# Key stacks loaded from per-slot parts in DRAM, first query splits read from PSUM, zero matmuls between the first score steps

**Profiler page.** One profiled execution on the slowest core, in us unless ns is written; L12 is line 12 of the kernel. 1 busy time (PEld: TensorE's weight loads), 2 busy tenths in 40 slices (PEclk: granted clock), 3 DMA queues, 4 the chain that ended last, 5 costly groups with the idle time before them and its releaser, 6 DMA issues.

```text
span 177.3 us, 2682 instructions; the slowest of 8 cores (174.3 to 177.3 us)
## 1 busy us (share of the span) xinstructions
PE 143.9 (81%) x962; PEld 78.4 (44%) x962; DVE 94.7 (53%) x266; ACT 63.5 (36%) x125; POOL 35.3 (20%) x88
## 2 busy tenths in 40 slices
PE   7959998788299999998687878896999979898220
PEld 2645775454023443343342555454975632544110
DVE  1397596346167998846257253242784242156733
ACT  2149769316512997675100122111101102402320
POOL 0042548410224245310010100101611010010001
PEclk9995799999855999999999999999988888888755
DMA  6898111221000000000006994000000000000000
GB/s 158 257 285 304 44 63 55 52 85 63 23 0 2 0 4 0 0 4 0 0 0 224 316 308 205 0 0 0 0 0 4 0 0 0 0 0 4 2 0 15
DMA packets 2923, 10.96 MB, mean 62 GB/s; under 512 B 460, under 2 KB 1757, under 8 KB 2398
## 3 DMA queue, kind: packets, MB, share of 16 engines
q1 hardware_dynamic: 2478, 9.77, 17.0%
q10 hardware_dynamic: 432, 1.02, 2.1%
HBM read 10.33 MB, written 0.46 MB: 61 GB/s over the span
## 4 chain that ended last, share of the span: by engine, by line
PE 51%; DVE 14%; issue 13%; DMA 8%; ACT 6%; POOL 3%; SPq 2%; POOLq 0%; DVEq 0%; ACTq 0%
DMA kh_buf<-neg_dram 6%; PE bank L694 5%; PE bank L602 4%; PE bank L910 3%; PE bank L927 3%; PE bank L661 3%; PE act_ring L938 3%; PE act_ring L679 3%; PE act_ring L614 2%; PE bank L549 2%; SPq L453 2%; PE bank L514 2%; DVE maxB L1420 2%; DMA k_dram<-kh_buf 2%; POOL rstd L1776 2%
## 5 line engine op out<-in xcount | busy, mean ns | idle before, releaser
L514 PE MATMUL act_ring<-identb 128*128 128x512 bf16 x84 | 24.1, 405 | 0.0
L1420 DVE TENSOR_REDUCE maxB<-bank 128x1 f32<-128x512 f32 x32 | 19.9, 683 | 7.0 <-PE bank L661 6.8
L1776 POOL TENSOR_TENSOR rstd<-var_eps,minus_half 128x2 f32<-128x2 f32 x6 | 4.2, 697 | 64.9 <-DVE var_eps L1665 38.9
L1122 ACT ACTIVATE sp_buf<-sp_buf,neg_max 128x128 f32<-128x128 f32 (+1 forms) x32 | 12.0, 445 | 6.0 <-DVE neg_max L1399 5.9
L661 PE MATMUL bank<-kh_buf,qv_buf 64*128 64x512 bf16 x32 | 10.2, 444 | 4.6 <-DMA kh_buf<-neg_dram 3.3
L514 PEld LDWEIGHTS act_ring<-identb 128*128 128x128 bf16 x84 | 8.1, 103 | 8.5 <-issue 5.1
L514 PE MATMUL bank<-identb 128*128 128x512 bf16 x38 | 11.1, 431 | 0.0
L1391 DVE TENSOR_TENSOR sp_buf<-bank,rel_q 128x512 f32<-128x512 f32 x12 | 8.1, 684 | 3.0 <-PE bank L602 2.9
L679 PE MATMUL act_ring<-qB,kh_buf 64*128 64x256 bf16 x64 | 9.6, 270 | 0.0
L1399 DVE TENSOR_REDUCE neg_max<-sp_buf 128x2 f32<-128x512 f32 (+1 forms) x12 | 8.1, 678 | 2.5 <-POOL sp_buf L1783 2.5
L602 PE MATMUL bank<-big 32*128 32x128 f32 (+1 forms) x64 | 7.8, 375 | 2.0 <-DVE sp_buf L1391 2.0
(11 more groups left out here) (265 smaller groups left out, 263.5 us busy)
## 6 DMA issues: line engine op xcount, KB each, us to landing
big<-in_light_consts SPq DMA_DIRECT2D x1, 2596.5 KB, 12.0
early<-in_w_light SPq DMA_DIRECT2D x1, 1920.0 KB, 17.0
wr<-in_w_routed SPq DMA_DIRECT2D x1, 1281.0 KB, 15.8
early<-in_w_xattn SPq DMA_DIRECT2D x1, 837.5 KB, 8.7
cst<-in_consts ACTq DMA_DIRECT2D x1, 544.0 KB, 6.6
wf<-in_w_ffn SPq DMA_DIRECT2D x1, 520.0 KB, 13.3
we<-in_w_xa SPq DMA_DIRECT2D x1, 384.5 KB, 11.6
k_dram<-kh_buf SPq DMA_DIRECT2D x1, 384.0 KB, 3.3
```

What stands on the lines that cost most here:

```text
L514: mm(bank[:, 0:512].rearrange("p (k n) -> p k n", n=P), identb[:, :], identb[:, :].rearrange("p (o n) -> p o n", o=1).to_broadcast([P, 512 ...
L1122: last = nc.scalar.activation(probs[:, n % 4, k * keys:(k + 1) * keys], scores[:, n % NSC, k * keys:(k + 1) * keys], ACT.Exp, bias=neg_max ...
L1420: v.tensor_reduce(maxB[:, b, t, 2 * pair + i:2 * pair + i + 1], ps[:, :], AX.X, ALU.max)\
```

**Old kernel.**

| what | value |
|---|---|
| time, median of 3 runs | 178.87 us (178.54 to 179.07) |
| the profiled execution's own time | 179.24 us |
| its span, slowest core (6) | 177.3 us; the others 174.3 to 176.6 us |
| mean granted TensorE clock | 0.881 on core 6, 0.908 to 0.926 on cores 0 to 5 |
| PE / PEld / DVE / ACT / POOL busy | 143.9 / 78.4 / 94.7 / 63.5 / 35.3 us |
| the chain that ended last, by engine | PE 51%, DVE 14%, issue 13%, DMA 8%, ACT 6% |
| its largest single group | the load of the key stacks, named kh_buf<-neg_dram, 6% |
| L1420 maxima of stage B, 128x512 | 32 of 683 ns |
| L1476, L1430 on VectorE, each once for a pair | 0.42 and 0.28 us |

**Reference program.**

```python
def _L0_attn_ref(x, Wq, Wk, Wv, Wo, bo, rel_emb):      # block 1
    scores = jnp.einsum('bhqd,bhkd->bhqk', q, k) * rel_emb[clip(|i - j|, 0, 16)]
    attn = softmax(where(causal, -inf, scores) / sqrt(hd))
    return (attn @ v) @ Wo + bo
def _L0_xattn_ref(q, k, v, mask, Wq, bq, Wk, bk, Wv, bv, Wo, bo):   # block 2, k = v = ctx
    qh = (q @ Wq.T + bq).reshape(Bsz, Sq, H, D).transpose(0, 2, 1, 3)
    kh = (k @ Wk.T + bk).reshape(Bsz, Skv, H, D).transpose(0, 2, 1, 3)
    attn = jnp.einsum('bhqd,bhkd->bhqk', qh, kh) * scale
    attn = softmax(where(valid, attn, -inf))
    return (attn @ vh) @ Wo.T + bo
...
x = _layernorm(x + _L0_attn_ref(x, ...))
x = _layernorm(x + _L0_xattn_ref(x, ctx_1024, ctx_1024, mask_BxS2_ik0, ...))
x = _layernorm(x + _L0_ffn_ref(x, ...))       # routed tokens: attention and gated FFN
x = _layernorm(x + _L1_attn_ref(x, ...))      # lightning attention
x = _layernorm(x + _L1_xattn_ref(ctx_1024, ctx_1024, x, ...))
x = _layernorm(x + _L1_ffn_ref(x, ...))       # ternary weights, depthwise convolution
```

**Modification.** The parts of the keys lie in DRAM once for each of the six slots, with each part stored as soon as it is made (three stores instead of one, the first to three slots, the second to two, the third to one). The stacks then come back in four loads, each of 48 rows at even distances and 4 KB of each row, and the two mask rows are sent for ahead of the stores. The orders of the parts in the slots of query and key are exchanged. For the first three pairs of queries ScalarE takes the high part straight from PSUM, with bias and mask in a new column of constants, and VectorE takes the rest from PSUM too; for pair 0 VectorE also makes the middle part and the low part. The fourth query matmul moves behind the first scores. The mask work of VectorE stands ahead of stage A's steps instead of behind the fourth. 4, 5 and 3 matmuls of zeros (128x512 bf16) stand behind the first three score steps of stage A.

```diff
@@ -53,7 +53,7 @@
 PARTS = 3
-Q_PARTS, K_PARTS = (0, 0, 0, 1, 1, 2), (0, 1, 2, 0, 1, 0)
+Q_PARTS, K_PARTS = (0, 1, 2, 0, 1, 0), (0, 0, 0, 1, 1, 2)
...
@@ -189,7 +176,7 @@
         a_wq, a_wk, a_pick, a_wv, a_wo, a_bo = cut(wa, [P, P, HPG, P, P, P])
-        b_wq, b_wk, b_wv, b_wo, b_bo, b_bv, b_bq, b_bk, b_after = cut(wx, [HP * P] + [P] * 5 + [HP, 1, 2])
+        b_wq, b_wk, b_wv, b_wo, b_bo, b_bv, b_bq, b_bk, b_after, b_bq_after = cut(wx, [HP * P] + [P] * 5 + [HP, 1, 2, HP])
         c_router, c_wq, c_wk, c_wv, c_wo, c_w1, c_w2, c_w3, c_g1, c_g2 = cut(
@@ -263,7 +250,7 @@
-        k_dram = nc.dram_tensor("k_dram", (B, PARTS, 2 * HD, HP, SK), BF16, kind="Internal")
+        k_dram = nc.dram_tensor("k_dram", (SLOTS, HD, 2, HP, SK), BF16, kind="Internal")
         QBUF = 4
@@ -398,6 +385,8 @@
         Q_AHEAD = 3
+        FIRST_Q = 2 + 2 + PAIRS + 3
         B_STEPS = NPAIR + HP
@@ -410,7 +399,7 @@
         E_SCORES = [(2 * len(ROPE_GROUPS) + 4 * LKV + 2 + t) % 4 for t in range(2)]
-        STACK_DMAS = 2 * (len(part_runs(K_PARTS)) + 1)
+        STACK_DMAS = 2 + 4
@@ -443,17 +432,24 @@
             sp.wait_ge(spare_ready, 32)
-            sp.wait_ge(kq_parts_ready, 2)
-            sp.dma_start(bass.AP(k_dram, 0, [[SK, P], [P * SK, PARTS], [1, SK]]), kq_parts[0][:, :, :])\
-                .then_inc(parts_stored, 16)
-            sp.wait_ge(parts_stored, 16)
             for i in range(2):
-                for c, count, part, step in part_runs(K_PARTS):
-                    src = bass.AP(k_dram, (part * 2 + i) * HD * HP * SK, [[step * P * SK, count], [HP * SK, HD], [1, HP * SK]])
-                    sp.dma_start(kB[PR * i + c * HD:PR * i + (c + count) * HD, 0, :, :], src).then_inc(stacks_ready[0], 16)
                 m = PR * i + ROW_MASK
...
                     .then_inc(stacks_ready[0], 16)
+            for c in range(PARTS):
+                if c < PARTS - 1:
+                    sp.wait_ge(split_step, 2 * (2 * c + 1))
+                else:
+                    sp.wait_ge(kq_parts_ready, 2)
+                copies = K_PARTS.count(c)
+                sp.dma_start(bass.AP(k_dram, K_PARTS.index(c) * P * SK, [[SK, P], [P * SK, copies], [1, SK]]),
+                             kq_parts[0][:, c:c + 1, :].to_broadcast([P, copies, SK])).then_inc(parts_stored, 16)
+            sp.wait_ge(parts_stored, 16 * PARTS)
+            for first in (0, HP // 2):
+                for i in range(2):
+                    src = bass.AP(k_dram, (i * HP + first) * SK, [[2 * HP * SK, ROW_MAX], [SK, HP // 2], [1, SK]])
+                    sp.dma_start(kB[PR * i:PR * i + ROW_MAX, 0, first:first + HP // 2, :], src)\
+                        .then_inc(stacks_ready[0], 16)
@@ -711,11 +707,11 @@
                     pe.wait_ge(xsT_ready, 1)
-                ps = for_act(qx_ready, n + 1)
+                ps = for_act(qr_ready if n < Q_AHEAD else qx_ready, n + 1 if n < Q_AHEAD else n + 1 - Q_AHEAD)
                 mm(ps[:, 0:S], b_wq[:, n * P:(n + 1) * P], xsT[0][:, :], start=True, stop=True).then_inc(act_full, 1)
...
             def step_B(s):
-                if 0 <= s + Q_AHEAD < NPAIR:
+                if 0 <= s + Q_AHEAD < NPAIR and s != 0:
                     queries_B(s + Q_AHEAD)
@@ -726,6 +722,8 @@
                     scores_B(s, 1)
+                if s == 0:
+                    queries_B(Q_AHEAD)
                 if 0 <= s < 2:
@@ -756,6 +754,8 @@
                     scores_A(m)
+                if m < 3:
+                    run_zeros((4, 5, 3)[m])
                 if m == 3:
@@ -1144,12 +1144,16 @@
                 ps = from_pe()
+                if n < Q_AHEAD:
+                    nc.scalar.activation(q_high[:, n % QBUF, :], ps[:, 0:S], ACT.Identity, scale=b_after[:, 0:1],
+                                         bias=b_bq_after[:, n:n + 1]).then_inc(qh_ready, 1)
+                    return
                 if n >= QBUF:
...
                     .then_inc(qx_ready, 1)
-                act.wait_ge(qx_ready, n + 1)
+                act.wait_ge(qx_ready, n + 1 - Q_AHEAD)
                 nc.scalar.activation(q_high[:, n % QBUF, :], q_full[:, n % QBUF, :], ACT.Copy, scale=b_after[:, 0:1])\
@@ -1164,7 +1168,7 @@
                     queries_B(s + Q_AHEAD)
-                if 0 <= s + Q_AHEAD - 1 < NPAIR:
+                if 0 < s + Q_AHEAD - 1 < NPAIR:
                     middle_B(s + Q_AHEAD - 1)
@@ -1370,6 +1374,8 @@
+            mask_B()
             def values_E():
@@ -1471,6 +1477,18 @@
                 dve.wait_ge(qh_ready, n + 1)
+                if n < Q_AHEAD:
+                    v.scalar_tensor_tensor(out=q_rest[:, n, :], in0=act_ring[(FIRST_Q + n) % 2][:, 0:S],
+                                           scalar=b_bq[:, n:n + 1], in1=q_high[:, n, :], op0=ALU.add, op1=ALU.subtract)\
+                        .then_inc(qr_ready, 1)
+                    if n == 0:
+                        dve.wait_ge(qr_ready, 1)
+                        v.tensor_scalar(q_middle[:, 0, :], q_rest[:, 0, :], b_after[:, 1:2], None, ALU.mult)\
+                            .then_inc(qm_ready, 1)
+                        dve.wait_ge(qm_ready, 1)
+                        v.tensor_tensor(qB[:, 0, 0, :], q_rest[:, 0, :], q_middle[:, 0, :], ALU.subtract)\
+                            .then_inc(qB_ready, 1)
+                    return
                 if n >= QBUF:
@@ -1504,8 +1522,6 @@
                         max_A(n - 1)
-                if m == 3:
-                    mask_B()
                 if (b := turn(m, 5, PPB)) is not None:
@@ -1843,7 +1859,7 @@
             def step_B(s):
-                if 0 <= s + Q_AHEAD - 2 < NPAIR:
+                if 0 < s + Q_AHEAD - 2 < NPAIR:
                     stack_B(s + Q_AHEAD - 2)
@@ -1898,7 +1914,7 @@
-    return w.reshape(len(w), HP, 2 * HD).transpose(0, 2, 1).reshape(len(w), D)
+    return w.reshape(len(w), HP, 2, HD).transpose(0, 3, 2, 1).reshape(len(w), D)
@@ -1915,6 +1931,11 @@
     return rows.reshape(P, 2)
+def where_parts_before(columns):
+    return np.where(parts_before()[:, 0:1] > 0, columns, np.float32(0.0))
@@ -1968,7 +1989,7 @@
                         query_stacks(a["L0_xattn_bq"][None, :], 1.0).reshape(HP, P).T, pairs_last(a["L0_xattn_bk"][None, :]).T,
-                        parts_before()]),
+                        parts_before(), where_parts_before(query_stacks(a["L0_xattn_bq"][None, :]).reshape(HP, P).T)]),
         "w_routed": cat([rows(a["L0_ffn_w_router"]), by_head_groups(wqkv[0:D].T), by_head_groups(wqkv[D:2 * D].T),
...
                          padded_to(a["L0_ffn_W2"], FC * P).T, chunks_of_rows(padded_to(a["L0_ffn_W3"].T, FC * P)),
```

More of the change, by code:

```diff
@@ L101, in lightning_constants @@
     return np.concatenate([select, *rope(tokens), *rope(np.arange(S)), inside, decay], 1).astype(np.float32)
[L104 to L114, removed]
 def spare_rows():
@@ L129 @@
 SLOTS = len(Q_PARTS)
-XATTN_W = HP * P + 3 * P + 2 * P + HP + 1 + 2
+XATTN_W = HP * P + 3 * P + 2 * P + HP + 1 + 2 + HP
 ROUTED_W = P + 2 * G * P + 2 * P + 3 * FC * P + 2
```

**Forecast.** Key loads bound stage B's first scores by 3.1 us, with the queries behind them. Scores 4.1, stage A 1.5 and first pairs 2.4 sum to 8.0 us, less 0.5: 7.5 us gained, 171.4 us, range 168.8 to 175.0.

**Effect.** The changed kernel takes 174.70 us as the median of 4 runs (172.58 to 176.72), against 178.97 us for the kernel before beside it. The profiled execution took 175.47 us and its slowest core, 5, spans 173.7 us. Cores 4 and 5 ran their last 50 us of it at a lower clock than the others, so the part behind the second layernorm is not read on core 5 alone.

What follows compares the result with a forecast made beforehand.

Steps and rivals of the forecast that it cites:

- The gain of 7.5 us: Whole kernel: 4.1 + 1.5 + 2.4 = 8.0 us, less 0.5 given back, giving 171.4 us; faster by over 0.3% at 0.94.
- The key stacks: Before stage B's first scores: stacks land at about 39 us instead of 48.0, so the queries bind instead of the loads.
- the reasons given for it: Key loads: last store a third as large, four issues replacing eight, mask rows out of the way.
- The clock of stage B: Stage B's first two pairs run at full clock with TensorE's wait nearly gone: 2.8 us at most, 2.4 taken.
- VectorE bind at 3.4 us for each pair: Stage B's first two pairs: at full clock VectorE's 3.4 us for each pair binds instead of about 4.8.
- The start of the scores: Stage B's first scores start 4.1 us earlier; xsT to the first query stack takes about 3.0 us instead of 4.0.
- Stage A, the step that failed: Stage A, 14 to 20 us: zeros in the gaps before keep TensorE's clock high, 1.5 us gained.
- The working of the 1.5: Stage A: 6 us of work at half clock needs 3, less some 0.7 for last zeros and waits for ScalarE.
- The 0.5 us that the forecast gave back for later waits: Taken off the 8.0 us sum for a lower clock or new waits later in the kernel: 0.5 us.

**Why the prediction was right, and where it missed.**

The change was forecast to bring 178.9 us down to 171.4, within 168.8 to 175.0; it took 174.7 us as the median, and by the ratio to the kernel before, 0.967, some 173.0. The direction was right, and the range by little: the median lies 0.3 us inside its slow end, and two of the four executions took longer, 175.47 and 176.72 us. The gain of 7.5 us was too large by 1.6 by the ratio. The main cause of the gain is that stage B's key stacks come back from DRAM in time: with this part of the change alone the kernel took 0.965 of before (0.958 to 0.972), as short as with the whole change.

**The key stacks.** The forecast said that they would land at about 39 us instead of 48 and leave the queries to bind. They were there by 38 us on the slowest core, and with this part alone the stretch between the rstd (GpSimd's reciprocal standard deviation) of the first and of the second layernorm fell from 51.76 us to 46.12 (means of 8 cores). The time of landing was right, but the reasons given for it, a smaller last store, four issues in place of eight and mask rows out of the way, are not enough for it; that the layout in DRAM changes how fast a load runs was not in the forecast. With early stores and mask rows, but the old layout and its six loads, the last issue came 2.5 us earlier and the wait behind it was still 11.48 us, to 46.3 us, at a DMA share of 0.35 falling to 0.12. From the first issue to the last packet those six loads took 13.6 to 14.7 us; six loads of the same sizes from the even layout took 7.4 to 8.7, and four loads of 48 rows 5.0 to 5.9.

What each half is worth depends on how it is counted. Early stores and mask rows alone brought the first scores from 9.33 to 7.50 us after rstd and the stretch to 48.01 us, which is 3.75 of the 5.64 us in the mean of the cores. But two of the eight cores still lost the clock behind the wait, and the slowest core sets the time: 177.03 us in the one execution, against 178.32 for the kernel before and 172.89 as the median with the even layout too. The even layout without the early stores was not run. As an estimate it would be enough: the last issue of the kernel before was at 37.3 us, six even loads landed up to 6.5 us behind theirs, and that makes 43.8 us, ahead of the first query stack at 44.9.

In the kernel before the source of a load was 3, 2 or 1 parts of 8 rows, unevenly apart; in the change it is 48 evenly spaced rows, and the share is 0.77 to 1.05. A share of 0.12 of 16 engines is 1.9 engines, and 0.17 is 2.7. The Trainium skill, in DMA: Bandwidth & Descriptors, section Why a DMA increments its semaphore by 16 and not by 1, says that a copy takes the largest number of engines up to 16 that divides the slowest dimension of both its patterns. By that rule 3 parts get 3 engines and 2 parts get 2, and 48 rows get 16; these shares agree with it.

**The clock of stage B.** That the first two pairs of heads would run at full clock, once TensorE no longer idled 3.3 us ahead of them, was forecast at 2.4 us, and at 2.8 at most. The clock was indeed 1.00 where it had been 0.50. With only 14 more identity matmuls in that wait, and loads and queries untouched, the stretch between the two rstd fell by 2.77 us, and the time to 0.985 of before (0.980 to 0.991). Of the 5.90 us which that stretch gained in the change, 3.52 are the earlier start of the scores (9.33 to 5.81 us after rstd) and the other 2.38 the faster pairs. That this is the forecast's figure is partly luck: on the slowest core of the kernel before the two pairs went from 9.52 us to 6.48, by 3.0 us, but on three of its eight cores only the first pair had run slowly. The forecast had VectorE bind at 3.4 us for each pair; they took 3.4 and 3.1.

**The start of the scores.** The forecast had them 4.1 us earlier; it was 3.5. The first query stack was ready 2.8 us after xsT (the layernorm's output, transposed), against 4.0 before and 3.0 forecast, but four identity matmuls stand in TensorE's queue between the third query and the first scores, which start 0.7 us after the stack is ready; the forecast had nothing for them. And what the shorter query path gave was mostly given back at once: with the keys' part alone the scores started 6.43 us after rstd, with the whole change 5.81, but the first pair then lasted 3.41 us instead of 2.88, since the fourth and the fifth query's matmuls both stood in front of the second pair. At the second layernorm 0.26 us was left of 0.62.

**Stage A, the step that failed.** The forecast was a gain of 1.5 us from matmuls of zeros that keep the clock up; stage A lost 0.76. The zeros did what was said, and slightly more: without them, and with the mask work put back, the first rstd came 1.63 us later in the mean, with the clock of 14 to 20 us at 0.50 to 0.60 instead of 1.00. (The working of the 1.5 is loose: half of 6 us less 0.7 is 2.3, and the other 0.8, for waits on ScalarE, was not worked out.) What the forecast left out is the mask work of VectorE, moved ahead of stage A's first step, where it delays the first weighing of the scores. It waited for a mask column of 2 KB, which landed 7.96 us after its issue, at 10.06 us on the slowest core; the DMA engines were busy with large loads meanwhile (a share of 0.92 from 8 to 11 us on core 6), though whether these held it up was not tried. In the kernel before it stood behind the fourth step, at 21.5 us, and waited for nothing. With it put back and all else as changed the kernel took 171.35 us, 0.956 of before, and the first rstd came 2.16 us earlier: 1.53 us of that is the first weighing (9.87 to 8.34 us), and the rest the clock, which fell on four cores in spite of the zeros: these took 29.9 to 31.4 us from the first weighing to rstd, the four others 28.8 as with the mask work put back (28.8 to 29.0). The core hit hardest had it at 0.59 over 14 to 20 us and its rstd at 41.18 us, where the others had 37.72 to 40.58. With the measured terms in the sum, 1.6 us for the zeros less 2.2 for the mask work and 5.9 for the rest, the gain is 5.3 us, inside the interval of what was measured (4.7 to 7.1). The 0.5 us that the forecast gave back for later waits answered to nothing that was seen.

**What to carry to other kernels.**

Work that is moved ahead in an engine's queue takes its waits with it: look up when the data of every wait in it land, small loads too (2 KB took 7.96 us here), before it is set in front of the first step. For a load that is spread over many partitions, lay the source out in DRAM so that the rows are evenly spaced and many, and read the DMA share while it runs: the share of 0.12 here, for microseconds, was that of a copy on two engines. A wait of TensorE can cost twice, once as it is and again in the half clock behind it; a run with matmuls into an unused bank during the wait measures the second part by itself, here 2.77 us.

**What was not expected of the hardware.**

The clock behind a wait is not the same on all cores: in the kernel with early stores and the old loads, core 2 idled 1.88 us ahead of the first scores and fell to 0.50, while core 1 idled 2.36 us and stayed at 1.00. Since the slowest core sets the time, the clock of two cores in eight decides it: core 2 spans 175.1 us there, core 1 170.9. What sets the two cores apart stays open.

A source given as 3 slots of 8 rows and as 24 rows made no difference where the slots' distance is eight rows: both issued the same load of 24 rows of 8 KB. Loads of 24, 16 and 8 such rows, evenly spaced, moved 57 to 115 GB/s at a share of 0.40 to 0.76, and four loads of 48 rows of 4 KB moved 143 to 242 GB/s at 0.77 to 1.05. The share counts the whole time of a packet, and that was not the same: by the medians of the cores a packet of 8 KB took 0.31 us from the old layout with early stores, where about 3 were under way at once, and 0.59 to 0.89 us in the six even loads, where about 11 were. So nearly four times as many packets at once gave about twice the speed; what they waited for was not tried.
